# First attention: the previous half's denominators between key and value projections, projections laid evenly over tiles 1 to 50

**Profile.** One profiled execution on the slowest core, in us unless ns is written; L12 is line 12 of the kernel. 1 busy time (PEld: TensorE's weight loads), 2 busy tenths in 40 slices (PEclk: granted clock), 3 DMA queues, 4 the chain that ended last, 5 costly groups with the idle time before them and its releaser, 6 DMA issues.

```text
span 3638.8 us, 73817 instructions
## 1 busy us (share of the span) xinstructions
PE 3543.7 (97%) x27546; PEld 1564.5 (43%) x27549; DVE 1858.4 (51%) x1946; ACT 2584.6 (71%) x2742; POOL 857.8 (24%) x1977
## 2 busy tenths in 40 slices
PE   7999999999999999999999999999999999999999
PEld 4333333335544444444444444443222222355654
DVE  4222222224287878797888888763321211155445
ACT  6999999995455555555555555549999999944442
POOL 1222222222222323222322222103332223210000
PEclk9999999999999999999999999999999999999999
DMA  6224232211201111111111111000000000020000
GB/s 201 95 80 111 81 102 83 101 67 53 77 30 40 41 40 41 41 40 41 36 44 36 42 39 41 17 23 6 4 4 4 4 6 27 2 71 14 1 1 6
DMA packets 102892, 163.15 MB, mean 45 GB/s; under 512 B 22452, under 2 KB 43344, under 8 KB 101040
## 3 DMA queue, kind: packets, MB, share of 16 engines
q1 hardware_dynamic: 102576, 158.69, 13.5%
HBM read 93.50 MB, written 65.14 MB: 44 GB/s over the span
## 4 chain that ended last, share of the span: by engine, by line
PE 77%; ACT 13%; issue 6%; DVE 2%; ACTq 1%; DMA 0%; SPq 0%; POOL 0%; DVEq 0%; POOLq 0%
PE ps L1109 20%; PE ps L1083 17%; PE ps L748 11%; ACT probs L1532 8%; ACT probs L1543 5%; PE ps L680 4%; PE ps L570 3%; PE ps L576 3%; PE ps L967 3%; PE ps L1298 2%; PE ps L949 2%; PE ps L1408 1%; PE ps L1425 1%; PE ps L1402 1%; PE ps L1281 1%
## 5 line engine op out<-in xcount | busy, mean ns | idle before, releaser
L1694 ACT ACTIVATE probs<-ps 128x1024 f32<-128x1024 f32 x808 | 783.7, 1023 | 577.1 <-PE ps L1083 309.4
L1543 ACT ACTIVATE probs<-ps 128x1024 f32<-128x1024 f32 x1200 | 1119.7, 1030 | 48.1 <-PE ps L680 41.0
L2715 DVE TENSOR_TENSOR vbuf<-vbuf,probs 128x1024 f32<-128x1024 f32 x784 | 1003.3, 1322 | 204.9 <-ACT probs L1694 201.4
L748 PE MATMUL ps<-probs,vst 128*32 128x512 f32 x6400 | 843.8, 598 | 27.1 <-ACT probs L1543 24.4
L1109 PE MATMUL ps<-probs,klo 128*64 128x512 f32 x1888 | 431.0, 599 | 0.0
L2458 DVE COPY qs<-ps 128x512 f32<-128x512 f32 (+1 forms) x208 | 142.2, 684 | 562.9 <-PE ps L576 279.7
L1932 POOL CAST kst<-kb 128x128 fp32r<-128x128 f32 (+1 forms) x800 | 252.8, 316 | 740.4 <-PE ps L748 593.6
L1532 ACT ACTIVATE probs<-ps 128x1536 f32<-128x1536 f32 x268 | 362.1, 1622 | 3.4 <-PE ps L728 1.8
L1109 PE MATMUL ps<-probs,qs 128*64 128x512 f32 x1376 | 313.7, 599 | 0.0
L1944 POOL COPY vst<-vbuf 128x36 f32<-128x36 f32 (+1 forms) x816 | 193.7, 237 | 438.6 <-PE ps L748 432.1
L2049 POOL CAST keys_b<-keys_a 128x512 fp32r<-128x512 f32 (+1 forms) x90 | 108.7, 1207 | 791.1 <-DMA klo<-kv_scratch 529.1
(11 more groups left out here) (505 smaller groups left out, 4044.9 us busy)
## 6 DMA issues: line engine op xcount, KB each, us to landing
kv_scratch<-qs SPq DMA_DIRECT2D x192, 256.0 KB, 2.0
keys_a<-kv_scratch SPq DMA_DIRECT2D x96, 256.0 KB, 2.6
klo<-kv_scratch SPq DMA_DIRECT2D x56, 256.0 KB, 2.9
qs<-kv_scratch SPq DMA_DIRECT2D x40, 256.0 KB, 2.9
kb<-k_scratch SPq DMA_DIRECT2D x12, 816.0 KB, 6.8
vbuf<-in_L_ffn_W SPq DMA_DIRECT2D x16, 256.0 KB, 3.0
kb<-in_L_ffn_W SPq DMA_DIRECT2D x16, 256.0 KB, 3.0
qz<-q_scratch SPq DMA_DIRECT2D x56, 64.0 KB, 2.1
```

Source lines behind the costliest of these rows:

```text
L748: mm = pe.matmul(ps[band, 6 + half, :], vst[:, r, band], probs[:, r, j * HT:(j + 1) * HT], start=start, stop=stop)
L1543: act.activation(probs[:, r, b * T:(b + 1) * T].rearrange("p (h n) -> p h n", h=2), ps[:, 2 * buf:2 * buf + 2, :], ACT.Exp, scale=HD8 ** - ...
L1694: act.activation(pr1[:, u % BUF1], ps[:, 2 * b:2 * b + 2, :], ACT.Exp, scale=HD64 ** -0.5)\
L2715: dve.tensor_tensor(sum1[:, odd, h], sum1[:, odd, h], e, ALU.add).then_inc(s["added"], 1)
```

**Starting point.**

- time, median of 3 runs: 3643.95 us (3641.63 to 3647.71)
- span of the profiled execution: 3638.8 us
- PE busy: 3543.7 us (97%)
- ACT busy: 2584.6 us (71%)
- DVE busy: 1858.4 us (51%)
- granted TensorE clock, mean: 0.996
- from one half's short last exponential to the next one's (455.95 to 554.49 us): 98.54 us

**Task.**

```python
q = (query @ Wq + bq).reshape(B, Nq, H, D).transpose(0, 2, 1, 3)      # query = layernorm(x), H = 16, D = 8
k = (key_value @ Wk + bk).reshape(B, Nkv, H, D).transpose(0, 2, 1, 3)  # key_value = ctx_768
v = (key_value @ Wv + bv).reshape(B, Nkv, H, D).transpose(0, 2, 1, 3)
attn = jnp.einsum('bhqd,bhkd->bhqk', q, k) * scale
attn = jnp.clip(attn, -CLAMP, CLAMP)
attn = jax.nn.softmax(attn, axis=-1)
x = jnp.einsum('bhqk,bhkd->bqhd', attn, v).reshape(B, Nq, Cq)
return x @ Wo + bo
```

**Modification.** The parts are listed in order, each with its columns, and laid by columns done so far: over tiles 3 to 50 in the first half, over tiles 1 to 50 in the other seven, where the denominators of the half before count as 512 columns between keys and values. The first key part now waits for the copy of the half before's sums (`acc_copied`) and the first value part for the copy of the denominators (`den_copied`). On VectorE, `previous8` moves from ahead of the key chunks to between key and value chunks, ahead of the sum of context columns (`csum`). The branch with the loop (`group`) follows in the same order.

```diff
@@ -78,8 +78,25 @@
 LAST1 = PU - 2
 BATCHES1 = [range(0, 3), range(3, 5)] + [range(i, i + 4) for i in range(5, LAST1, 4)]
 LENT1 = 5
-PARTS = 2 * JOBS
-PART_AT = [RING, RING] + [2 * RING + k * (ST - 2 * RING) // (PARTS - 2) for k in range(PARTS - 2)]
+GRAIN = HT // 2
+PARTS = [(m, c, p0, min(p0 + GRAIN, CHUNKS[c][1])) for m in range(2) for c in range(NC) for p0 in range(0, CHUNKS[c][1], GRAIN)]
+
+
+def parts_by_tile(first, sums):
+
+    at = [[] for _ in range(ST)]
+    total = sum(p1 - p0 for _, _, p0, p1 in PARTS) + sums * HT
+    begun = 0
+    for m, c, p0, p1 in PARTS:
+        if sums and (m, c, p0) == (1, 0, 0):
+            at[first + begun * (ST - first) // total].append(None)
+            begun += HT
+        at[first + begun * (ST - first) // total].append((m, c, p0, p1))
+        begun += p1 - p0
+    return at
+
+
+PARTS_AT = [parts_by_tile(RING, 0)] + [parts_by_tile(1, 1)] * (2 * NG - 1)
 DENS = {0: 0, 1: 2 * NG, 2: 2 * NG + NP}
 NKV = 3
 ONES = 3072
@@ -556,7 +573,9 @@
                         if m == 0 and c == 0 and p0 == 0:
                             pe.wait_ge(s["in_wkv"], g * 64 + 32 * half + 32)
                             if half or g:
-                                pe.wait_ge(s["den_copied"], g * 2 + half + DENS[0])
+                                pe.wait_ge(s["acc_copied"], g * 2 + half + SUMS[0] + 2)
+                        if m == 1 and c == 0 and p0 == 0 and (half or g):
+                            pe.wait_ge(s["den_copied"], g * 2 + half + DENS[0])
                         if p0 == 0:
                             pe.wait_ge(s["kv_moved"], (g * 2 + half) * JOBS + m * NC + c + 1)
                         last = c == NC - 1 and p1 > TAIL_AT
@@ -773,10 +792,15 @@
                                 denominators(g * 2 - 1, 1)
 
                         first = (g * 2 + half) * ST + TILES[layer]
-                        stream(first, lambda *at: qk(half, *at), lambda *at: av(g, half, *at), last_sums)
                         if n == 0:
-                            projections1(g, half, [(m, c, 0, HT) for m in range(2) for c in range(NC)])
+                            stream(first, lambda *at: qk(half, *at), lambda *at: av(g, half, *at))
+                            projections1(g, half, [(0, c, 0, HT) for c in range(NC)])
+                            if half or g:
+                                pe.wait_ge(s["kv_moved"], (g * 2 + half) * JOBS + NC + 1)
+                            last_sums()
+                            projections1(g, half, [(1, c, 0, HT) for c in range(NC)])
                         else:
+                            stream(first, lambda *at: qk(half, *at), lambda *at: av(g, half, *at), last_sums)
                             for c in CHUNKS_IN.get(g * 2 + half, ()):
                                 next_keys(g * 2 + half, c, 0, HT)
                             if g * 2 + half == CENTRED:
@@ -789,6 +813,8 @@
 
                 def previous_sums(gh):
                     pe.wait_ge(s["acc_copied"], gh + SUMS[layer] + 2)
+                    if n == 0:
+                        pe.wait_ge(s["kv_moved"], gh * JOBS + NC + 1)
                     for j in range(G):
                         cut = slice(32 * j, 32 * j + 32)
                         mm = pe.matmul(ps[cut, 7 - gh % 2, :], dsel[:, cut], sums[:, gh - 1, :], start=True, stop=True)
@@ -807,11 +833,12 @@
                             elif gh + 1 < 2 * NG:
                                 queries_ready((gh + 1) // 2, 1 - half)
                                 qk(1 - half, at + 1, 0)
-                            projections1(g, half, [divmod(k // 2, NC) + (k % 2 * (HT // 2), (k % 2 + 1) * (HT // 2))
-                                                   for k in range(PARTS) if PART_AT[k] == t])
+                            for part in PARTS_AT[gh][t]:
+                                if part:
+                                    projections1(g, half, [part])
+                                else:
+                                    previous_sums(gh)
                             av(g, half, at, t % RING, t == 0, t + 1 == ST)
-                            if t == RING - 1 and gh:
-                                previous_sums(gh)
 
                 def half_job(job, gh, k):
                     job(gh, k // 2, k % 2 * (HT // 2), (k % 2 + 1) * (HT // 2))
@@ -2462,9 +2489,9 @@
                     with dve.If(mode >= 1):
                         maxima(layer, p, G, 2 * ST, CLIP)
                         shifts8(p)
-                    previous8(gi, par, half)
                     for m in range(2):
                         if m:
+                            previous8(gi, par, half)
                             dve.reduce_sum(csum[0:C, bass.ds(p, 1)],
                                            ctxT[0:C, bass.ds(p * (SP // (2 * NG)), SP // (2 * NG))], AX.X)
                         for c in range(NC):
```

**Forecast.** The prediction took TensorE to set the pace in the first attention, with waits adding in full: 10 and 12 us of new waits less 12.6 us removed, about 9 us slower, 3653 us, range 3645 to 3660.

**Outcome.** New time over old: 1.0056, so slower.

The changed kernel takes 3663.9 us (median of 5 runs, 3663.57 to 3666.29) against 3643.95 us before (3641.63 to 3647.71): a ratio of 1.0056, 95% interval 1.0044 to 1.0069. It is slower, by more than forecast.

The account below looks back on a forecast made before the run.

Parts of the forecast that it names:

- TensorE sets the pace, so waits add in full: First attention: TensorE runs a steady tile without a wait, 1.87 us; its work stays the same and each changed wait adds in full.
- strongest way to the other side: Both new waits fall into time TensorE loses to exponentials anyway; only the gain stays, about 3632 us; faster by over 0.2%: 0.10.
- The gain, 1.6 to 1.8 us in a later half: Waits for exponentials and the denominators' copy go: about 12 us over seven later halves, plus 0.6 in the first.
- Two chunks that share a tile: Tile 17, in the first half tiles 19 and 43: second part waits for VectorE's copy, 9 x 1.1 = 10 us.
- VectorE's chain ahead of the first value chunk: Tiles 25 to 28: VectorE moves value chunk 0 by 7.7 us, TensorE is there at 6.0; seven waits, 12 us.
- 22 - 12.6, about 9 us slower: Whole kernel: 22 us of new waits less 12.6 us of removed waits, giving 3653 us; slower by over 0.2%: 0.59.

**Why the prediction was wrong.**

It said 3653 us, 3645 to 3660. The direction held; the time, 3663.9 us, lies outside the range.

In what follows "the stage" is the first attention. It runs in eight halves, counted from 0, of 51 tiles each. In a half, chunks of keys and values for the second attention go through one PSUM bank, most of them in two parts, and the change laid these parts evenly over the tiles.

**Main cause of the outcome.** VectorE must empty the bank after each chunk, and the change took the spare time out of that exchange in four places. TensorE's waits for VectorE's copies in the stage came to 25.2 us in the profile, while the waits that the change removed were 11.2 us; the stage grew from 786.66 to 803.15 us. With the four causes taken out together (loads spread behind stores, VectorE's loop written out, no tile shared by two chunks, the sum of context columns after the second value chunk) the kernel ran in 3633.13 us, 11.6 us under the kernel before beside it instead of 20 over.

**TensorE sets the pace, so waits add in full: right.** With the tiles shared by two chunks taken out alone, each of the five halves in which nothing else disturbed TensorE became 1.0 us shorter, by the one wait that it had. This also answers the forecast's strongest way to the other side, that the new waits fall into time lost to the exponentials anyway.

**The gain, 1.6 to 1.8 us in a later half from tiles in which TensorE had waited for exponentials or the denominators: right, to some tenths.** The six waits of the trace of before add up to 1.85 us and not to 2.0. By the list of waits some 1.5 us of them went in each later half. With the four edits together a later half takes 97.23 us, of which 0.51 us is a remaining wait for VectorE; 98.54 less 96.72 is 1.8 us.

**Two chunks that share a tile, the second waiting for the first one's copy, 9 times 1.1 us: right in kind and size.** The gap between the parts was 1.45 us where 0.45 would do, so 1.0 was lost each time. Taken out alone, they gave 9.4 us of the stage, but in that run half 2 gave nothing and half 4 2.0 us, as TensorE's clock fell for longer in the one and not at all in the other. That the sum fits so well is in part luck.

**VectorE's chain ahead of the first value chunk, 7 times 1.7 us: right in kind, a little large.** VectorE had to copy and invert the denominators, multiply, and take the sum of context columns first. ScalarE stood 1.40 to 1.52 us for each. Moving only the 0.99 us sum behind the second value chunk gave 6.1 us.

**The step that failed is the sum, "22 - 12.6, about 9 us slower": 22 us of waits that come less 12.6 us of waits that go.** It was built from one half between steady neighbours and multiplied by seven, so it held only what comes in every half. Two waits come once, and both are missing:

- Half 2 took 105.84 us instead of 99.2 to 99.3. Behind the stores of half 1, SP issues 19 loads for later stages, from 264.39 to 279.35 us, and the first store of half 2 stands behind them at 282.34. Chunks are copied earlier than before, so the fourth found no free buffer, and TensorE waited 5.29 us. It then ran for some 2 us at a lower clock: values took 1.93 us instead of 1.04. With the loads put one behind each store of half 1, half 2 took 99.2 us and the stage 7.1 us less.
- Half 4 took 102.89 us. VectorE stood 5.25 us where its loop returns, and TensorE waited 2.30 us for it; before, a wait of 5.46 us at the same place left room for such a halt. With the loop and the branch in it written out half 4 took 99.2 us and the stage 4.4 us less. The Trainium skill, page "Runtime: NRT & Kernel Launch", section "Instruction fetch mechanics", says that a taken branch to code outside of what the engine holds must fetch it before it can go on. The trace agrees in kind, with its 5.25 us of halt without a releaser, but no run here shows a fetch, and none took the loop away without the branch.

Together they are (105.84 - 99.26) + (102.89 - 99.26) = 10.2 us. The stage without them is 6.3 us longer than before, where the sum said 9. The rest of the difference between the times, about 3.5 us (20.0 less 16.5), lies outside of the stage, where nothing changed and runs of one kernel differ as much (the kernel before took 3641.55 to 3650.26 us in 26 runs beside the experiments); what made it so is open. With the two waits added the forecast would have come near the measured 20 us, but partly by luck: its recurring part was some 3 us too large, and the 3.5 us outside made up for that.

**What the trace of before already showed.** SP's queue stood in the loads for later stages until 277.8 us and issued the first store of half 2 at 280.83, with the fourth copy at 283.61. Such a store landed 2.0 us after its issue (median), so the room to come earlier was an estimated 0.8 us. And VectorE was idle for 5.5 us at the start of each later half: idle time of an engine that is not the bottleneck, in which something else may be hidden.

**What to carry to other kernels.**

Work laid evenly over time removes the gaps of the engine that sets the pace, but here the gaps were also the time in which the other engines got ready. Before filling them, go through every exchange in the filled stretch (one bank, a ring of store buffers, a loop's return, a queue shared with other loads) and ask how early its other side can be ready. Look at each repetition, not at one and its multiple: what comes once, at a loop's edge or beside a batch of loads, is found only there.

**What the runs showed of the hardware.**

- A halt of 5.25 us of VectorE at its loop's return, with no releaser in the profile (5.57 to 5.63 us in the three other kernels that kept the loop: loads spread, shared tiles kept to one chunk, the sum of context columns later); none with the loop and the branch in it written out.
- TensorE's clock after a wait. Windows of the changed kernel in half 2 (us; length, busy time of PE, PEld, DVE, ACT and POOL with their instructions, granted clock, DMA share, GB/s):

```profile
286.00:288.20 2.20, 2.20 (x16) 0.35 (x8) 0.00 (x0) 0.00 (x0) 0.00 (x0) 0.53 0.98 214
288.20:367.00 78.80, 76.59 (x1025) 29.27 (x1029) 20.02 (x25) 74.98 (x80) 18.70 (x82) 1.00 0.29 92
```

After 5.3 us without a matmul the granted clock was 0.53, nearly all of the stretch at 1.2 GHz, and back at full speed from 288.2 us on. The wait of 5.29 us so cost half 2 6.6 us; in half 4 a wait of 2.30 us cost 3.6 us in the same way, with 0.50 granted from 476.2 to 479.0 us.

A wait of that length did not always bring the clock down. With shared tiles kept to one chunk, TensorE waited 2.67 us at the same place in half 4, and the clock stayed at 1.00 behind it:

```profile
472.15 0.64 PE L593 MATMUL ps<-ctxT,w 128*32 128x256 f32 x8 [2.67 <-DVE qs L2489]
```

```profile
472.10:474.90 2.80, 2.75 (x33) 1.02 (x36) 0.08 (x1) 0.78 (x1) 0.46 (x2) 1.00 0.24 94
```

That half 4 took 100.89 us, 2.6 over its neighbours (98.14 to 98.27), so the wait cost no more than itself. With the loads spread it was the same, after a wait of 2.62 us. With the sum of context columns later the wait was 2.67 us again, and the clock fell to 0.53 and 0.50 from 475.0 to 478.0 us. No run here shows what decides between the two.
